# One fill product for every two heads in the second attention

## The diff under test

`fill` is issued only where `s` is even. For odd heads nothing stands between the wait for the bank and the scores. Everything else, the waits too, is as before.

```diff
@@ -790,7 +790,8 @@
                     ahead, hd, there = max_head(k, s)
                     if is_pair(k):
                         scores_free(pe)
-                        fill(s, p)
+                        if s % 2 == 0:
+                            fill(s, p)
                     if there:
                         scores_max_free(pe)
                     for half in range(2):
```

## What the kernel has to compute

```python
def _L0_attn_b_ref(x, W_qkv, b_qkv, W_out, b_out):
    qkv = jnp.einsum('bse,fe->bsf', x, W_qkv) + b_qkv
    qkv = qkv.reshape(b, HEADS, -1, 3 * HEAD_DIM)          # 16 heads of 8
    q, k, v = jnp.split(qkv, 3, axis=-1)
    score = jnp.einsum('bhqd,bhkd->bhqk', q, k) / np.sqrt(HEAD_DIM).astype(np.float32)
    weights = jax.nn.softmax(score, axis=-1)
    context = jnp.einsum('bhqk,bhkd->bhqd', weights, v)
    context = jnp.transpose(context, (0, 2, 1, 3)).reshape(b, -1, EMB)
    out = jnp.einsum('bse,fe->bsf', context, W_out) + b_out
    return out
x = L0_attn_a_x
x = x + attn_a(layernorm(x)); x = x + ffn(layernorm(x))
x = x + attn_b(layernorm(x)); x = x + ffn(layernorm(x))
```

## Baseline

| | before |
|---|---|
| median of 3 runs | 2852.48 us (2849.79 to 2853.35) |
| the profiled execution: its time, its span | 2855.11 us, 2853.3 us |
| PE busy over the span | 2619.6 us (92%) |
| DVE busy | 2219.5 us (78%) |
| ACT busy | 1473.2 us (52%) |
| POOL busy | 1659.8 us (58%) |
| mean granted TensorE clock | 0.973 |
| fill products in the page's groups | x512, 203.0 us, 397 ns each |

### Profiler output for the unedited kernel

How to read it: one execution, slowest core, us unless ns; L and a number is a source line. 1 busy time by engine, 2 the same in 40 slices (tenths; PEclk the granted TensorE clock), 3 DMA queues, 4 the chain that set the end, 5 groups by cost and what they waited for, 6 DMA issues and landing times. The chain is left out here.

```text
span 2853.3 us, 88268 instructions
## 1 busy us (share of the span) xinstructions
PE 2619.6 (92%) x30352; PEld 2053.7 (72%) x30352; DVE 2219.5 (78%) x6507; ACT 1473.2 (52%) x2693; POOL 1659.8 (58%) x2341
## 2 busy tenths in 40 slices
PE   5779999999999997679999999979999999999997
PEld 4659999999999996323333333348999999999996
DVE  5768888888888886846656666638888888888885
ACT  4545555555555552126656656645555555555552
POOL 2247777777778774312212212138777777777774
PEclk9989999999999998959999999989999999999999
DMA  3000000000000001331111111000000000000002
GB/s 121 0 9 20 18 18 18 17 17 17 18 18 18 18 19 32 140 51 24 22 18 23 17 23 20 3 5 20 18 18 18 18 18 18 18 17 17 17 18 75
DMA packets 168707, 72.75 MB, mean 25 GB/s; under 512 B 141360, under 2 KB 150832, under 8 KB 167728
## 3 DMA queue, kind: packets, MB, share of 16 engines
q1 hardware_dynamic: 168624, 71.61, 10.9%
HBM read 21.24 MB, written 16.78 MB: 13 GB/s over the span
## 5 line engine op out<-in xcount | busy, mean ns | idle before, releaser
L258 PE MATMUL ps_g<-diag,onehot 128*128 128x64 f16 x8192 | 522.4, 246 | 24.8 <-PEq L1189 12.3
L602 DVE TENSOR_REDUCE row_max<-ps_sim 128x2 f32<-128x512 f32 x512 | 350.7, 692 | 210.5 <-DVEq L601 206.8
L258 PE MATMUL ps_w<-h_parts,w_high 128*128 128x128 f16 x5120 | 484.7, 219 | 28.4 <-PEq L1165 28.2
L258 PEld LDWEIGHTS ps_g<-diag,onehot 128*128 128x128 f16 x8192 | 476.6, 123 | 47.5 <-issue 45.4
L1091 ACT ACTIVATE act<-ps_w 128x512 f32<-128x512 f32 x640 | 380.4, 595 | 227.1 <-ACTq L1090 226.8
L258 PEld LDWEIGHTS ps_pv<-up_rows,hid 128*128 128x128 f32 x4096 | 476.9, 192 | 24.0 <-issue 6.6
L258 PE MATMUL ps_pv<-up_rows,hid 128*128 128x128 f32 x4096 | 478.5, 275 | 4.6 <-PEq L1199 4.5
L258 PE MATMUL ps_w<-h_parts,w_low 128*128 128x128 f16 x2560 | 456.1, 219 | 0.0
L258 PEld LDWEIGHTS ps_w<-h_parts,w_high 128*128 128x128 f16 x5120 | 393.2, 98 | 61.7 <-issue 50.0
L658 ACT ACTIVATE prob_b<-ps_w 128x512 f32<-128x512 f32 x512 | 302.8, 597 | 234.2 <-ACTq L657 233.0
L921 DVE TENSOR_TENSOR hid<-ps_g,act 128x512 f32<-128x512 f32 x512 | 341.0, 684 | 93.0 <-DVEq L916 93.0
(11 more groups left out here) (131 smaller groups left out, 4919.7 us busy)
## 6 DMA issues: line engine op xcount, KB each, us to landing
diag<-w_parts_t SPq DMA_DIRECT2D x512, 64.0 KB, 2.0
qkv_scratch<-qkv_sb SPq DMA_DIRECT2D x32, 384.0 KB, 2.5
rows<-qkv_scratch SPq DMA_DIRECT2D x32, 384.0 KB, 4.5
x_all<-in_x SPq DMA_DIRECT2D x4, 1024.0 KB, 10.7
out_x<-x_all SPq DMA_DIRECT2D x1, 4096.0 KB, 11.1
w_full<-in_down_t SPq DMA_DIRECT2D x1, 1024.0 KB, 6.2
up_rows<-in_up_rows SPq DMA_DIRECT2D x1, 1024.0 KB, 14.3
wq_rows<-in_wq_rows SPq DMA_DIRECT2D x1, 256.0 KB, 3.7
```

Source lines behind the costliest of these rows:

```text
L258: return pe.matmul(o, l, r, start=start, stop=stop)
L602: dve.tensor_reduce(row_max[:, p % 2, :, hd], ps_sim[:, hd % 2, :].rearrange("p (s r) -> p s r", s=2), AX_X, ALU.max).then_inc(b_smax_free, 1)
```

## Expected

TensorE was taken to bound the second attention, with VectorE and ScalarE close behind. Removed fills return 82 us, new waits take 20, so 62 us gained: likeliest 2790 us, range 2765 to 2865 us, if the clock holds.

## On the chip

Change in run time: -0.97%.

The changed kernel took 2835.95 us (median of 20 runs, 2813.54 to 2915.96) against 2855.1 us before (20 runs, 2845.77 to 2866.27). The ratio is 0.9903, with a 95% interval of 0.988 to 0.9926: about 1% faster, where 2790 us had been forecast. The spread grew from 20.5 to 102.4 us.

The account below looks back on a forecast made before the run.

Parts of the forecast that it names:

- That TensorE sets the pace there: Second attention: in a steady 20 us TensorE is busy for 19.02 us, VectorE for 13.42, ScalarE for 12.90.
- A fill removed gives back 0.32 us, 2.56 us a batch, less 0.6 us of new waits: Second attention: 256 fills at 0.32 us return at most 82 us; waits in 32 batches take about 20 us.
- The clock holds, since the share of full-row work over two steps goes only from 66% to 59%: Second attention: fills and values go from 1.22 of 1.84 us to 0.90 of 1.52, so the clock stays up.
- The rival, a clock at 0.50 in the whole stage at 2990 us: Second attention: 59% is too little, a head needs 1.50 us instead of 1.23; chance of slower 0.27.
- the sum: Second attention: 82 us from removed fills minus about 20 us of new waits, 62 us gained.

Follow-up runs that it names:

- the kernel with narrow fills: Changed kernel with a 512-column fill over the head's 26 rows instead of 128 added at odd heads: 2906.94 us, 1.0209 of the kernel before.

## Looking back

### Why the prediction was wrong

The main cause of the outcome: taking half of the full-row fill products out of the second attention made a batch 1.2 us shorter at full clock, and taking out the two of them at the end of the batch let TensorE's clock fall to 1.2 GHz there, four times in the profiled execution, which gave back 35 of 60 us. With those two fills (heads 13 and 15) put back alone, the kernel took 2806.8 us, 0.9823 (0.978 to 0.9866) of the kernel before, against 0.9903 (0.988 to 0.9926) for the change, which took 2835.95 us; with two fills put back at heads 5 and 7 instead, 2864.99 us. With the same two taken out of the kernel before, it became slower, 1.0045 (1.0015 to 1.0076), at an unchanged batch of 19.1 us. In the profiled executions falls began at the end of batches (some 30 in each) in the three kernels without those two fills that keep others, and in none of the kernels that have them.

- *That TensorE sets the pace there.* Right: fewer fills shortened the batch while VectorE and ScalarE did the same work.
- *A fill removed gives back 0.32 us, 2.56 us a batch, less 0.6 us of new waits.* Mis-sized: 62 us were forecast from it, and 31 batches gave back 37. A batch at full clock gave back 1.2 us. Before, TensorE waited 0.72 us ahead of head 5 and 0.27 us ahead of the next batch's head 0 in each batch, 1.0 us; after, it waited 0.87, 0.28, 0.22 and 0.60 us, 2.0 us. So 1.0 us a batch of the saved time turned into waits for ScalarE and VectorE, not 0.6. Some 0.4 us more went because scores behind a transpose start 0.56 us after it began, where a fill had started 0.46 us after (1503.23 to 1503.79 against 1538.39 to 1538.85), and the like. Three of the eight fills taken out (heads 5, 13 and 15) had stood in front of such waits: put back at heads 13 and 15 they left the batch at 17.9 us, and one more at head 5 added 0.15 us.
- *The clock holds, since the share of full-row work over two steps goes only from 66% to 59%.* This is the step that failed. Behind the falls the clock lay at 0.50 for 109 us of the stage (three times 24 us and once 37.5). The average was the wrong measure. Ten fills a batch held the clock at batch ends or not, depending on where they stood, and fourteen of sixteen did not hold it when the two at the end were missing. What the engine did before three of the four falls: three waits of 0.28, 0.22 and 0.60 us close together, with mostly narrow scores and products with the values between. The same waits stood at the other batch ends, where the clock held, and why it fell at some and not at others stays open. The estimate also gave the 0.58 us of the values the weight of a fill; with no fill and all of the values the clock lay at 0.50. And it took the share over 1.84 us for two steps, where a batch of 19.1 us has 2.4 us for two heads, the rest being transposes, the projection and waits.
- *The rival, a clock at 0.50 in the whole stage at 2990 us.* Not what the change did, but close to what the kernel with no fill at all did: 2976.55 us, 24.0 us a batch, at 0.50 in nearly the whole stage. Its ground, a low clock where narrow scores run without fills, stands.
- *What the sum left out.* Two pauses of 3.6 us in the kernel before, in which code is brought in, 14.7 us with the low clock behind them, were gone after; the first full batch ran 8 us faster, as it reached 1.00 sooner, and why sooner was not tried. Without these 23 us, which nobody had forecast, the two profiled executions would lie 2 us apart and not 25. That the change still gained 19 us in the median is luck as far as the prediction goes.

The time varies between runs as the falls do. In the changed kernel the fastest and the slowest of 20 executions had spans of 2811.7 us at a mean clock of 0.969 and 2914.1 us at 0.921. Time at half clock is 2 x (1 - clock) x span, 174 and 460 us: 286 us more at half clock for 102 us more of time, 0.36 us each. A fall of 24 us then costs some 8.5 us, as the three in the trace did (8.5 to 9.0 us).

The Trainium skill says in "TensorE: Matmul & The Clock Gate", under "What's actually happening", that a gate sets the clock to one of two levels by how busy the engine has been. The two levels agree with the trace. Busy time as the profile shows it does not: with no fill, TensorE was busy for 19.15 of 20 us at 0.50. The same page of the Trainium skill, under "A second HAM failure mode: psum-queue depth-cycling", says that small idles between groups of matmuls make the clock swing. The trace of the changed kernel agrees: the longest wait ahead of its four falls was 0.77 us.

### What to carry to other kernels

Work that only keeps TensorE's clock up earns its place by where it stands: try full-row products at the places where the engine waits for a bank, where they cost little (two of them at the batch's end cost nothing, one at head 5 0.15 us), and take them out where the engine is dense (eleven placed so took 2802.01 us against 2855.1 with sixteen). Judge the clock by the place of the loop where several waits lie close together, not by the mean, and look at several executions, since a clock that sometimes falls shows in the spread (102 us here against 20.5). When a loop body gets shorter, look at the code queue too: a part of the gain can be a pause that is gone.

### What was not expected of the hardware

- TensorE was busy for 96% of the time (19.15 of 20 us) at half clock: with no fill, only narrow scores over 24 or 26 rows, the values and the transposes, the stage stayed at 0.50 nearly throughout.
- Once fallen, the clock stayed low for 24 us in the middle of the stage of the changed kernel, 10 to 14 us in the kernels with 14 and 16 fills (with 14 also three times 3.4 us), and once 72 us with ten, though TensorE was then busy nearly without a break (19.27 of 20 us from 1600 us on in the changed kernel).
- The pauses followed the code that was brought in: 37 or 38 code packets and no pause inside the batches, 47 and one (4.68 us), 56 and two (3.63 and 3.57 us), 65 and three (4.01, 3.89 and 3.67 us), 9 packets more for each. These are single executions. A longer loop body goes with more packets, but it is not the number of products alone: the kernel with narrow fills has as many as the kernel before (30352) and brought in 65 packets against 56. How the code is held and brought in was not tried.
